# A subtraction of the edge summation moves from VectorE to GpSimd, in the last mixer layer of a graph kernel

## The chip, the cores and the metric

The kernel runs on one core of a Trainium2 chip. The metric is the device time of one execution in microseconds (us), the median of the runs shown. TensorE (PE) multiplies matrices, VectorE (DVE), ScalarE (ACT) and GpSimd (POOL) work element by element, and SyncE (SP) issues transfers. Each engine works through its own queue of instructions in order, and the queues are tied to each other by semaphores. SBUF is the memory on the chip, PSUM the accumulators that TensorE writes.

## The reference

All is f32. There are 6250 nodes with 256 features, 106250 edges with 64 attributes, sorted by target node; `src` is an edge's other node.

```
xn = layernorm(x)
# graph part: mean of the edge attributes by src, then two layers
sums   = segment_sum(edge_attr, src)            # 6250 x 64
counts = segment_sum(ones, src)
h   = relu(concat(xn, sums / max(counts, 1), u[0]) @ W1 + b1)
gnn = h @ W2 + b2
# mixer part: 4 layers on xn
for i in range(4):
    y = y + linear_attention(layernorm(y))      # 8 heads, softmax of queries and keys apart
    y = y + gelu(layernorm(y) @ mW1[i] + mb1[i]) @ mW2[i] + mb2[i]
x = x + gnn + y
# experts: each node goes to one of 32 small two-layer networks
x = x + relu(relu(z @ fW1[e] + fb1[e]) @ fW2[e] + fb2[e])     # z = layernorm(x), e = argmax(z @ rw.T + rb)
```

## The kernel before

The 6250 nodes are 50 tiles of 125, worked on in 25 groups of two. The mixer is run as `passes`: a first pass over the groups for the keys and queries of layer 0 (l = -1), then for each layer l = 0 to 3 steps t = -1 to 24. A step does the perceptron of group t and the attention of group t + 1, and, below layer 3, the keys and queries of the next layer. The order of work is written out by hand for each engine in its own `step` function. Semaphores count the finished instructions.

Products with the perceptron's weights are made of three: a value is split into a high half, rounded to fp32r, and a low half, the difference of value and high half, also fp32r. ScalarE makes the high halves, VectorE the low ones.

Layer 3 has no next layer. In its steps the kernel sums the edge attributes instead, in 153 segments of 1024 edges, six in a step (`seg_turns`). The edges were sorted by `src` in earlier layers, by scatters that GpSimd issues (line 812). One segment n is this:

- SyncE loads its rows into `rows_in[n % 6]` (the first four buffers lie in the tile `staging`), after the low half and `kb` of segment n - 6 are done.
- GpSimd makes `kb` (line 823, 128x8): which node of the tile each edge belongs to.
- VectorE makes `oh` (line 1645, 128x1000): the one-hot matrix, out of `iota_node` and `kb`.
- ScalarE makes the high half of the attributes in `ehl[n % 4]` (line 1045, 128x512), and VectorE the low half (`seg_low`, line 1653, 128x512).
- TensorE multiplies `oh` by `ehl`, 8 products, into PSUM, two turns after VectorE's `oh`.
- VectorE adds PSUM to `agg` (line 1633), and needs for that a tile number, which it loads into registers for three segments at once.

`ehl` and `oh` have four buffers, freed by TensorE (`s_pe`). One turn of VectorE, `seg_turn(n)`, does the low half of segment n - 1, the addition of n - 3 and `oh` of n. In a step of layer 3 VectorE's queue holds:

```
turn 0 | res += down(t-1) | turn 1 | hidh_lo 0 | turn 2 | hidh_lo 1 | attention residual, statistics, ve |
turn 3 | hidh_lo 2 | turn 4 | xh | hidh_lo 3 | turn 5 | h_lo | res += bias
```

`hidh_lo` (line 1448) is the low half of the perceptron's hidden values for one of four chunks; TensorE's `down` waits for it. `xh` (line 1412) is the normalised attention output; TensorE transposes it. It waits for `r`, the root that GpSimd makes from `ve` (line 790, `attention_root`). GpSimd's queue in a step of layer 3 holds `kb` of three segments, the root, `kb` of three more. After the last step the remaining three segments and two turns follow, and then the graph part.

Of the kernel before, what the change touches and what calls it, by code (L numbers as in the profile page):

```python
# [11 lines left out]
ALU = mybir.AluOpType  # L12
# [18 lines left out]
EA = 64  # L31
# [6 lines left out]
ESEGS = ETILES + TILES - 1  # L38
# [19 lines left out]
RIN = 6  # L58
# [57 lines left out]
def build(nc, x, src, edge_attr, u, gW1, gb1, gW2, gb2, Wq, Wk, Wv, Wo, bo, ln1_g, ln1_b, mW1, mb1, mW2, mb2,  # L116
# [9 lines left out]
    with ctx:  # L126
        def sb(name, shape, dt=F32, where=None):
            return (where or ctx).enter_context(nc.sbuf_tensor(name, shape, dt))
# [51 lines left out]
        ehl = [sb(f"ehl{i}", [128, SEGR, 2 * EA + 2], F32R, seg_place) for i in range(4)]  # L180
        rows_in = [staged_rows[:, i * SEGR * ROW:(i + 1) * SEGR * ROW].rearrange("p (r c) -> p r c", r=SEGR) for i in range(4)]
# [162 lines left out]
        def sems(names):  # L344
            return [ctx.enter_context(nc.semaphore(n)) for n in names.split()]
# [44 lines left out]
        s_kb, s_oh, s_hi = sems("s_kb s_oh s_hi")  # L390
        s_lo, s_pe, s_add, s_ones = sems("s_lo s_pe s_add s_ones")
# [45 lines left out]
        def edges_in(n):  # L437

            return ROWS_IN[n % RIN], 16 * (n // RIN + 1)
# [105 lines left out]
        def f32(ap):  # L545
            return ap.bitcast(F32)

        def seg_turns(t):

            return range(SEG_STEP * t, SEG_STEP * (t + 1)) if 0 <= t < GROUPS else ()  # L550
# [195 lines left out]
        def _(pool):  # L746
# [45 lines left out]
            def attention_root(l, g):  # L792
                root(ve1, a_ve, nth(l, g), r1, a_root)

            def forward_root(l, g):
                root(ve2, f_ve, nth(l, g), r2, f_root)

            def key_sum(l, g):
                if l < 1:
                    sum_exponentials(pool, nc.gpsimd, l, g)  # L800

            def scatter(span):
                for i in range(*span):
                    c, j = i // CH, i % CH
                    slot = c % 2
                    if j == 0:
                        pool.wait_ge(pos_ready, placed(c))
                        pool.wait_ge(SCATTERED[slot], 16 * CH * (c // 2))
                        own_step(nc.gpsimd.tensor_copy(stage[:, slot, :, EA], src_f[:, c * CH:(c + 1) * CH]))
                        pool.wait_ge(p_step, own[0])  # L810
                        pool.wait_ge(ATTR[slot], 16 * (c // 2 + 1))
                    nc.gpsimd.indirect_dma_start(  # L812
                        out=edges_sorted, out_offset=bass.IndirectOffsetOnAxis(ap=pos_i[:, i:i + 1], axis=0),
                        in_=stage[:, slot, j, :], in_offset=None).then_inc(SCATTERED[slot], 16)

            def seg_kind(n):
                if n == 0:
                    pool.wait_ge(c_ready, LAYERS)
                    pool.wait_ge(q_out, 16 * ALL)
                pool.wait_ge(*edges_in(n))  # L820
                if n >= 4:
                    pool.wait_ge(s_oh, n - 3)
                nc.gpsimd.tensor_tensor(kb[:, n % 4, :], rows_in[n % RIN][:, :, EA], ekind[:, n:n + 1].to_broadcast((128, SEGR)),  # L823
                                        ALU.subtract).then_inc(s_kb, 1)

            def step(l, t):
                before, after = SCATTER.get((l, t), ((0, 0), (0, 0)))
                if 0 <= l < LAYERS - 1 and t >= 1:
                    forward_root(l, t - 1)
                scatter(before)  # L830
                segs = seg_turns(t) if l == LAYERS - 1 else ()
                for n in segs[0:3]:
                    seg_kind(n)
                if l >= 0 and t + 1 < GROUPS:
                    attention_root(l, t + 1)
                for n in segs[3:]:
                    seg_kind(n)
                if l < LAYERS - 1:
                    for g in WEIGH_AT.get(t, ()):
                        key_sum(l + 1, g)  # L840
                scatter(after)

            def drain(l):
# [7 lines left out]
                scatter(after)  # L851

            passes(step, drain)
            for n in range(SEG_STEP * GROUPS, ESEGS):
                seg_kind(n)


            pool.wait_ge(f_res, ALL)
# [386 lines left out]
        def _(dve):  # L1245
# [376 lines left out]
            def seg_tiles(n, count):  # L1622

                _, tiles = nc.values_load_multi_w_load_instructions(
                    ekind_i[0:1, n:n + count], engines=[mybir.EngineType.DVE], min_val=0, max_val=TILES - 1)
                return tiles

            def seg_add(n, tile):
                o = agg[:, bass.ds(tile, 1), :].rearrange("p a c -> p (a c)")
                dve.wait_ge(s_pe, n + 1)  # L1630
                if n:
                    dve.wait_ge(s_add, n)
                nc.vector.tensor_tensor(o, o, SEG_BANK[n % 2][0:P, 0:2 * EA + 2], ALU.add).then_inc(s_add, 1)

            def seg_prep(n):
                if n == 0:
                    dve.wait_ge(c_ready, LAYERS)
                    dve.wait_ge(q_out, 16 * ALL)
                    for i in range(4):
                        nc.vector.memset(f32(ehl[i][:, :, EA:EA + 2]), 1.0).then_inc(s_ones, 1)  # L1640
                    dve.wait_ge(s_ones, 5)
                dve.wait_ge(s_kb, n + 1)
                if n >= 4:
                    dve.wait_ge(s_pe, n - 3)
                nc.vector.tensor_tensor(oh[n % 4][:, :, :], iota_node[:, :].unsqueeze(1).to_broadcast((128, SEGR, P)),  # L1645
                                        kb[:, n % 4, :].unsqueeze(2).to_broadcast((128, SEGR, P)), ALU.is_equal).then_inc(s_oh, 1)

            def seg_low(n):
                if n >= 4:
                    dve.wait_ge(s_pe, n - 3)  # L1650
                dve.wait_ge(*edges_in(n))
                dve.wait_ge(s_hi, n + 1)
                nc.vector.tensor_tensor(ehl[n % 4][:, :, EA + 2:2 * EA + 2], rows_in[n % RIN][:, :, 0:EA],
                                        f32(ehl[n % 4][:, :, 0:EA]), ALU.subtract).then_inc(s_lo, 1)

            seg_kinds = {}

            def seg_turn(n):
                if 1 <= n <= ESEGS:
                    seg_low(n - 1)  # L1660
                if n >= 3:
                    if n % 3 == 0:
                        seg_kinds.update(zip(range(n - 3, n), seg_tiles(n - 3, 3)))
                    seg_add(n - 3, seg_kinds[n - 3])
                if n < ESEGS:
                    seg_prep(n)
# [34 lines left out]
            def step(l, t):  # L1701
# [7 lines left out]
                for n in segs[0:1]:  # L1709
                    seg_turn(n)  # L1710
# [292 lines left out]
            for i in range(1, FSEGS + 5):  # L2003
                if i - 1 < FSEGS:
                    n = i - 1
# [4 lines left out]
                if i >= 5:  # L2010
                    n = i - 5
# [510 lines left out]
```

## Time and profile before

| | |
|---|---|
| median of 3 runs | 2760.43 us (2760.0 to 2762.88) |
| time of the profiled execution | 2760.43 us |
| its span in the profile | 2757.8 us |
| TensorE busy | 2607.0 us (95%) |
| VectorE busy | 2148.8 us (78%) |
| ScalarE busy | 1600.6 us (58%) |
| GpSimd busy | 1525.1 us (55%) |
| the stage of layer 3 | 1853 to 2344 us: TensorE busy 484.61, VectorE 456.46, GpSimd 67.54 |

A row of an engine's work gives its start, its time, the engine and line, what it writes and reads, and in brackets how long the engine was idle before it and what ended the wait. Busy time is the time in which an instruction was in the engine, held up or not. Two instructions that follow each other directly on VectorE overlap in the rows by some 0.08 us, so that the distance of their starts is shorter than the time of one. The granted clock is TensorE's, 1.00 for 2.4 GHz and 0.50 for 1.2 GHz.

### The profile page before, as it was taken

The page shows a single profiled execution, that of the slowest core. Times are in us where ns is not written, and L with a number is a line of the kernel's source. Part 1 is how long each engine was busy: PE and PEld are TensorE (multiplying, and loading weights), DVE is VectorE, ACT ScalarE, POOL GpSimd, SP SyncE. Part 2 cuts the span into 40 slices and gives each one's busy share as a digit, 9 for nine tenths or more (in the row PEclk, how much of TensorE's full clock was granted, in tenths as well). Part 3 has the DMA queues.
Part 4 walks back from the last instruction along what each step waited for, and adds up shares of the span by engine and source line. Part 5 has one row for each costly group of instructions (what it writes and reads, how often), then busy time and mean ns, then how long its engine had stood idle before and what let it go on. Part 6 is the DMA issues. An engine that isn't in the chain of part 4 may idle for free.

```text
span 2757.8 us, 57795 instructions
## 1 busy us (share of the span) xinstructions
PE 2607.0 (95%) x19601; PEld 2450.6 (89%) x19601; DVE 2148.8 (78%) x5073; ACT 1600.6 (58%) x3127; POOL 1525.1 (55%) x1598
## 2 busy tenths in 40 slices
PE   4888999999999999999899999989999999899698
PEld 2666899999989999999899999979999999899665
DVE  8988677777776777777677777779999999699754
ACT  0545466666645666665466666645545554677375
POOL 2135577777778877777787777741111111056455
PEclk7999999999999999999999999999999999899799
DMA  6011444343233222322422222234333332232252
GB/s 133 30 50 43 124 92 98 82 93 85 52 81 97 62 64 58 68 55 60 108 62 61 67 63 60 53 85 128 99 94 100 94 99 71 63 89 58 62 156 72
DMA packets 281805, 218.66 MB, mean 79 GB/s; under 512 B 171344, under 2 KB 220564, under 8 KB 281515
## 3 DMA queue, kind: packets, MB, share of 16 engines
q1 hardware_dynamic: 230444, 173.33, 24.3%
q0 software_dynamic: 51072, 41.66, 7.5%
q8 instruction: 160, 2.62, 0.4%
q14 instruction: 129, 1.06, 0.1%
HBM read 137.05 MB, written 80.92 MB: 79 GB/s over the span
## 4 chain that ended last, share of the span: by engine, by line
PE 75%; DVE 10%; POOL 7%; issue 5%; DMA 2%; ACT 1%; SPq 0%; DVEq 0%; POOLq 0%; ACTq 0%
PE bank L412 69%; POOL edges_sorted L812 6%; PE bank L2025 5%; DVE scr L1322 2%; PE bank L2493 1%; POOL r L790 1%; DMA queries<-qn 1%; DVE bn_x L1248 1%; DVE kmask L1307 1%; DMA staging<-in_edge_attr 1%; DVE qstat L1555 0%; DVE qstat L1566 0%; DVE xh L1412 0%; DVE kmax L1485 0%; PE bank L2171 0%
## 5 line engine op out<-in xcount | busy, mean ns | idle before, releaser
L812 POOL DMA_INDIRECT edges_sorted<-staging,pos_i x850 | 1074.3, 1264 | 246.5 <-issue 229.8
L953 ACT ACTIVATE hid<-bank,b1p 128x250 f32<-128x250 f32 x800 | 331.6, 466 | 315.9 <-PE bank L412 313.7
L412 PE MATMUL bank<-h_hi,w_hi 128*128 128x250 f32 x1600 | 479.1, 299 | 3.7 <-DVE h_lo L1432 3.5
L412 PE MATMUL bank<-w_hi,hidh_hi 128*125 128x256 f32 x1600 | 470.1, 294 | 0.0
L412 PE MATMUL bank<-w_hi,hidh_lo 128*125 128x256 f32 x1600 | 452.1, 283 | 0.0
L412 PE MATMUL bank<-w_lo,hidh_hi 128*125 128x256 f32 x1600 | 450.8, 282 | 0.0
L412 PE MATMUL bank<-h_hi,w_lo 128*128 128x250 f32 x1600 | 448.5, 280 | 0.0
L412 PE MATMUL bank<-h_lo,w_hi 128*128 128x250 f32 x1600 | 444.9, 278 | 0.0
L1448 DVE TENSOR_TENSOR hidh_lo<-hid,hidh_hi 128x500 fp32r<-128x500 f32 x400 | 270.5, 677 | 177.6 <-ACT hidh_hi L959 171.3
L790 POOL TENSOR_TENSOR r<-ve,minus_half 125x2 f32<-125x2 f32 x175 | 145.7, 832 | 466.6 <-DVE ve L1408 464.0
L959 ACT CAST hidh_hi<-hid 128x500 fp32r<-128x500 f32 x400 | 243.8, 610 | 122.8 <-PE bank L412 116.4
L412 PEld LDWEIGHTS bank<-h_hi,w_hi 128*128 128x128 f32 x1600 | 304.1, 190 | 8.2 <-DVE h_lo L1432 5.6
L412 PEld LDWEIGHTS bank<-h_lo,w_hi 128*128 128x128 f32 x1600 | 305.2, 191 | 1.9
L412 PEld LDWEIGHTS bank<-w_hi,hidh_hi 128*125 128x125 f32 x1600 | 299.3, 187 | 6.0 <-DVE hidh_lo L1448 3.8
L412 PEld LDWEIGHTS bank<-h_hi,w_lo 128*128 128x128 f32 x1600 | 301.7, 189 | 0.0
L412 PEld LDWEIGHTS bank<-w_lo,hidh_hi 128*125 128x125 f32 x1600 | 298.9, 187 | 2.1
L412 PEld LDWEIGHTS bank<-w_hi,hidh_lo 128*125 128x125 f32 x1600 | 298.4, 186 | 0.0
L966 ACT COPY qT<-bank 128x500 f32<-128x500 f32 x100 | 57.7, 577 | 247.8 <-PE bank L2025 247.8
L412 PE MATMUL bank<-xh,ek 125*128 125x256 f32 x800 | 195.2, 390 | 6.7 <-DVE acc L1545 4.1
L412 PE MATMUL bank<-mmat,qT 128*125 128x256 f32 x800 | 190.0, 380 | 3.6 <-issue 3.6
L1645 DVE TENSOR_TENSOR oh<-iota_node,kb 128x1000 fp32r<-128x1000 f32 x153 | 181.7, 1188 | 1.6 <-POOL kb L823 1.5
L412 PE MATMUL bank<-wqk_hi,h_hi 128*125 128x256 f32 x600 | 170.5, 284 | 3.4 <-DVE h_lo L1474 3.4
(300 smaller groups left out, 6453.8 us busy)
## 6 DMA issues: line engine op xcount, KB each, us to landing
staging<-edges_sorted SPq DMA_DIRECT2D x103, 260.0 KB, 2.7
staging<-in_edge_attr SPq DMA_DIRECT2D x50, 531.2 KB
queries<-qn SPq DMA_DIRECT2D x100, 250.0 KB
qin<-queries SPq DMA_DIRECT2D x100, 250.0 KB
edges_sorted<-staging,pos_i POOLq DMA_INDIRECT x850, 3.5
rows_in<-edges_sorted SPq DMA_DIRECT2D x50, 260.0 KB, 2.7
yin<-tokens_sorted SPq DMA_DIRECT2D x80, 130.0 KB, 2.2
tokens_sorted<-tri SPq DMA_DIRECT2D x40, 256.0 KB
```

The costliest lines, as they stand in the source:

```text
L412: return nc.tensor.matmul(o, left, right, start=start, stop=stop, skip_group_check=True)
L790: nc.gpsimd.tensor_tensor(o[:, :], ve[:, :], minus_half[:, :], ALU.pow).then_inc(done, 1)
L812: nc.gpsimd.indirect_dma_start(out=edges_sorted, out_offset=bass.IndirectOffsetOnAxis(ap=pos_i[:, i:i + 1], axis=0), in_=stage[:, slot, j, ...
L953: a = nc.scalar.activation(hid[c % 2][:, j, :], chunks(PH[c % 2])[:, j, :], ACT.Gelu, bias=b1p[:, 2 * c + j:2 * c + j + 1])
L959: nc.scalar.copy(hidh[c % 2][0][:, :, :], hid[c % 2][:, :, :]).then_inc(f_hi, 1)
L966: nc.scalar.copy(qT[:, :, :], chunks(PQT)).then_inc(q_copied, 1)
L1248: nc.vector.bn_stats(st[:, t, :], res_row(t)).then_inc(v_step, 1)
L1307: nc.vector.tensor_scalar(kmask[k % MASKS][:, 0:ECOL], kind16[:, :], float(k), None, ALU.is_equal).then_inc(e_mask, 1)
L1322: nc.vector.copy_predicated(pos_f[:, part], mask.bitcast(U16), PH[u % 2][0:P, 0:width]).then_inc(e_acc, 1)
L1448: nc.vector.tensor_tensor(hidh[c % 2][1][:, :, :], hid[c % 2][:, :, :], f32(hidh[c % 2][0][:, :, :]), ALU.subtract).then_inc(f_lo, 1)
L1645: nc.vector.tensor_tensor(oh[n % 4][:, :, :], iota_node[:, :].unsqueeze(1).to_broadcast((128, SEGR, P)), kb[:, n % 4, :].unsqueeze(2).to_b ...
L2025: a = nc.tensor.transpose(o[0:128, c, j * n:(j + 1) * n], i[:, j, c * 128:(c + 1) * 128], ident[0:n, 0:n])
```

## The change

The low half of the edge attributes is made by GpSimd. GpSimd's `seg_kind` becomes `seg_low`: after `kb` of segment n it waits for TensorE to have freed the buffer and for ScalarE's high half of segment n, and then does the subtraction with the same operands as VectorE did. VectorE's `seg_low` and its call in `seg_turn` go. The order of everything else stays. The semaphore `s_lo`, on which TensorE's product and the loads wait, is now raised by GpSimd.

```
@@ GpSimd @@
-            def seg_kind(n):
+            def seg_low(n):
...
                 nc.gpsimd.tensor_tensor(kb[:, n % 4, :], rows_in[n % RIN][:, :, EA], ekind[:, n:n + 1].to_broadcast((128, SEGR)),
                                         ALU.subtract).then_inc(s_kb, 1)
+                if n >= 4:
+                    pool.wait_ge(s_pe, n - 3)
+                pool.wait_ge(s_hi, n + 1)
+                nc.gpsimd.tensor_tensor(ehl[n % 4][:, :, EA + 2:2 * EA + 2], rows_in[n % RIN][:, :, 0:EA],
+                                        f32(ehl[n % 4][:, :, 0:EA]), ALU.subtract).then_inc(s_lo, 1)
@@ its three callers @@
-                    seg_kind(n)
+                    seg_low(n)
@@ VectorE @@
-            def seg_low(n):
-                if n >= 4:
-                    dve.wait_ge(s_pe, n - 3)
-                dve.wait_ge(*edges_in(n))
-                dve.wait_ge(s_hi, n + 1)
-                nc.vector.tensor_tensor(ehl[n % 4][:, :, EA + 2:2 * EA + 2], rows_in[n % RIN][:, :, 0:EA],
-                                        f32(ehl[n % 4][:, :, 0:EA]), ALU.subtract).then_inc(s_lo, 1)
...
             def seg_turn(n):
-                if 1 <= n <= ESEGS:
-                    seg_low(n - 1)
                 if n >= 3:
```

## Rows read from the trace of the kernel before

**Rows 1.** The page, part 1: busy time, share, instructions.

```profile
PE 2607.0 (95%) x19601; PEld 2450.6 (89%) x19601; DVE 2148.8 (78%) x5073; ACT 1600.6 (58%) x3127; POOL 1525.1 (55%) x1598
```

**Rows 2.** Busy time of each engine in one step of layer 3.

```profile
core 0: us, PE busy (x) PEld busy (x) DVE busy (x) ACT busy (x) POOL busy (x), PEclk, DMA share, GB/s
...
2144.40:2163.80 19.40, 19.40 (x162) 18.96 (x162) 18.16 (x34) 10.05 (x21) 2.52 (x7) 1.00 0.36 98
```

**Rows 3.** Waits from 1880 to 2310: total us, times, longest.

```profile
DVE agg L1633 <- issue: 24.9, 21, 1.5
...
PEld bank L412 <- DVE hidh_lo L1448: 3.6, 21, 0.2
```

**Rows 4.** VectorE in order of time, one step of layer 3.

```profile
2144.80 0.68 DVE L1653 TENSOR_TENSOR ehl<-rows_in,ehl 128x512 fp32r<-128x512 f32 x1
2145.40 0.27 DVE L1633 TENSOR_TENSOR agg<-agg,bank 125x130 f32 x1
...
2148.11 1.18 DVE L1645 TENSOR_TENSOR oh<-iota_node,kb 128x1000 fp32r<-128x1000 f32 x1
...
2154.09 0.17 DVE L1408 TENSOR_SCALAR ve<-mv 125x2 f32<-125x2 f32 x1
...
2156.04 0.29 DVE L1633 TENSOR_TENSOR agg<-agg,bank 125x130 f32 x1 [1.14 <-issue]
...
2159.87 0.72 DVE L1412 TENSOR_SCALAR xh<-res,mv,r 125x256 f32<-125x256 f32 x2
```

**Rows 5.** Two lines by themselves: ns least, median, most; first and last start.

```profile
L1653 DVE TENSOR_TENSOR ehl<-staging,ehl x103: 674/682/697, 1855.7 to 2340.6; 128x512 fp32r<-128x512 f32 x103
...
L572 POOL TENSOR_TENSOR es<-es,ek x18: 1262/1268/1288, 113.0 to 296.7; 125x512 f32<-125x512 f32 x18
```

**Rows 6.** ScalarE in order of time, high halves of the same step.

```profile
2144.46 0.62 ACT L1045 CAST ehl<-staging 128x512 fp32r<-128x512 f32 x1
...
2147.65 0.62 ACT L1045 CAST ehl<-staging 128x512 fp32r<-128x512 f32 x1
...
2149.92 0.62 ACT L1045 CAST ehl<-staging 128x512 fp32r<-128x512 f32 x1
```

**Rows 7.** VectorE and GpSimd side by side, key stage and layer 0.

```profile
112.80 0.64 DVE L1322 COPY_PREDICATED scr<-kmask,bank 125x426 f32<-125x426 uint16 x1
...
112.98 1.27 POOL L572 TENSOR_TENSOR es<-es,ek 125x512 f32<-125x512 f32 x1 [6.91 <-ACT ek L1008]
...
269.26 1.27 POOL L572 TENSOR_TENSOR es<-es,ek 125x512 f32<-125x512 f32 x1 [2.43 <-ACT ek L1008]
...
269.70 1.37 DVE L1485 TENSOR_TENSOR kmax<-kmax,kr 125x512 f32<-125x512 f32 x1
...
441.84 0.86 DVE L1412 TENSOR_SCALAR xh<-res,mv,r 125x256 f32<-125x256 f32 x2
```

**Rows 8.** GpSimd in order of time, layer 3: root and `kb`.

```profile
1844.50 0.72 POOL L790 TENSOR_TENSOR r<-ve,minus_half 125x2 f32<-125x2 f32 x1 [12.37 <-DVE ve L1408]
1854.28 0.20 POOL L823 TENSOR_TENSOR kb<-staging,ekind 128x8 f32<-128x8 f32 x1 [9.05 <-DMA staging<-edges_sorted]
...
1865.98 0.51 POOL L823 TENSOR_TENSOR kb<-staging,ekind 128x8 f32<-128x8 f32 x1 [1.72 <-DVE oh L1645]
...
2154.34 1.11 POOL L790 TENSOR_TENSOR r<-ve,minus_half 125x2 f32<-125x2 f32 x1 [13.42 <-DVE ve L1408]
...
2324.51 1.11 POOL L823 TENSOR_TENSOR kb<-rows_in,ekind 128x8 f32<-128x8 f32 x1 [2.31 <-DVE oh L1645]
...
2332.02 0.51 POOL L823 TENSOR_TENSOR kb<-staging,ekind 128x8 f32<-128x8 f32 x1 [1.39 <-DVE oh L1645]
```

**Rows 9.** TensorE's first product of the stage, and two stretches with its clock.

```profile
1856.53 1.28 PE L412 MATMUL bank<-ehl,oh 128*125 128x130 f32 x5 [3.65 <-DVE ehl L1653]
...
60.00:100.00 40.00, 33.47 (x158) 24.38 (x157) 33.48 (x77) 24.31 (x47) 13.18 (x2) 0.95 0.07 20
...
1853.00:1863.00 10.00, 6.47 (x32) 6.50 (x33) 8.26 (x16) 5.16 (x11) 2.44 (x4) 0.66 0.80 227
```

**Rows 10.** VectorE, the first `oh` of the stage.

```profile
1854.58 1.20 DVE L1645 TENSOR_TENSOR oh<-iota_node,kb 128x1000 fp32r<-128x1000 f32 x1 [1.54 <-POOL kb L823]
```

More of the change, by code:

```diff
@@ L836, in step @@
                 for n in segs[3:]:
-                    seg_kind(n)
+                    seg_low(n)
                 if l < LAYERS - 1:
@@ L854, in _ @@
             for n in range(SEG_STEP * GROUPS, ESEGS):
-                seg_kind(n)
+                seg_low(n)
             pool.wait_ge(f_res, ALL)
```

## The prediction

> **What bounds the kernel now.** I went through the page, then the stretches, the waits, the order of time of one step, and last the places where VectorE and GpSimd meet.
>
> The engine shares say that TensorE is busy 95% of the span and VectorE 78% [rows 1]. That is an average over stages, so I looked for the stage that the diff touches. The edge summation runs inside layer 3, from 1853 to 2344 us. In one step of it [rows 2] TensorE is busy for all 19.40 us, VectorE for 18.16, ScalarE for 10.05 and GpSimd for 2.5. So there are two candidates, and the waits decide between them [rows 3]. VectorE's only idle time of any size is 24.9 us in 21 steps put down to "issue". It never runs dry. TensorE waits for VectorE's `hidh_lo` 21 times, up to 0.2 us each (3.6 us in all). The order of time shows why [rows 4]: VectorE's instructions follow each other start on end for the whole step. The idle stretch of 1.14 us before the fourth `agg` is the register load for the next three tiles. VectorE paces this stage at 19.40 us, and TensorE stands only 3.6/21 = 0.17 us below it: its own pace would be about 19.2 us. GpSimd is idle most of the time, but is last in one place: `kb` needs it for each `oh`.
>
> **What the change takes from VectorE.** One `seg_low` per segment, 153 in all. Its row has 0.68 us [rows 5], but a start-to-start distance in a full queue of 0.60 us (2144.80 to 2145.40) [rows 4]. Six a step are 3.6 us: VectorE's own chain falls to 19.4 - 3.6 = 15.8 us. The most that this can bring is TensorE's margin, 0.2 us in each of 24 steps, so 5 us. VectorE's other work isn't touched, and the wait that stood in front of `seg_low` goes with it.
>
> **What it adds to GpSimd.** No row shows this subtraction on GpSimd. The nearest is `es` on the same engine, 125x512 f32 with two inputs: 1.27 us [rows 5]. I take 1.27. The output is fp32r and one input has a row distance of 130, which may make it dearer. Nothing suggests that it is cheaper. GpSimd then has 6 x 1.27 + 2.5 = 10.1 us a step, half of its time. By throughput it would be hidden.
>
> **What stands behind it in the queue.** GpSimd now does `kb` n, low n, `kb` n+1. Low n waits for ScalarE's `ehl` n, so `kb` n+1, `oh` n+1 on VectorE and all that VectorE has behind it wait too. Before, `kb` ran up to three segments ahead. In the step that starts on TensorE at 2143.36, ScalarE ends its first three halves at 1.7, 4.9 and 7.2 us [rows 6]. Adding 1.27 and the `kb` of 0.2, `kb` 1 comes at 3.2 and `kb` 2 at about 6.4 us. VectorE reached `oh` 1 at 4.75 (2148.11) [rows 4] and `oh` 2 2.5 us later. So this order alone costs nothing. The root of the next group's variance stands behind low 2, which would be done at about 8.5, before `ve` is there at 10.9 (2154.09 + 0.17) [rows 4]. The row loads wait for the low half of six segments back, almost a step earlier: no cost.
>
> **What the two engines cost each other.** This decides. In the key stage GpSimd's 1.27 us addition meets VectorE's work [rows 7]. `kmax` (both inputs in SBUF, the size of `seg_low`, 0.68) starts at 269.70, takes 1.37 us, and ends 0.54 after GpSimd's end at 270.53. `xh` in layer 0, beside a scatter of GpSimd, takes 0.86 in place of 0.72 [rows 4, 7]. But the masked copy out of PSUM at 112.80 takes 0.64 and ends while GpSimd goes on to 114.25. The other way round [rows 8], `kb` takes 0.51 or 1.11 us in place of 0.20 when it asks just after `hidh_lo` has begun, and ends with one or two of VectorE's instructions; the root takes 1.11 beside a `seg_low` for 0.72 alone. So an instruction of VectorE with both inputs in SBUF and one of GpSimd exclude each other for their whole length. In layer 3 that holds for `oh`, `hidh_lo`, the bias addition and, by its row, `xh`. It doesn't for `agg`, both residuals, `h_lo` and the statistics.
>
> Before, GpSimd held this path for small things. Now it holds it 1.27 us six times a step. A low half that has waited ends 1.11 us after VectorE's instruction (as the root: 0.16 less than alone); the held one ends 0.55 later [rows 7], so at 1.66 and not at 0.60. Price: 1.06. `kb` behind it (0.16) adds up to 0.12 where `oh` comes next, and free instructions between take their length off. Walked through one step by these prices:
> - low 0 comes behind `oh` 0, with `res` and `agg` (0.8 us) as cover, then `kb` 1: 0.58
> - low 1 behind `hidh_lo` 0, then `kb` 2: 1.18
> - low 2 behind `oh` 2, holding `hidh_lo` 1: 1.06
> - low 3 after root and `kb` 3, partly under the register load of 1.14: 0.70
> - low 4 behind `oh` 4, holding `xh`: 1.06
> - low 5 behind `hidh_lo` 2 or 3, with `agg` as cover: 0.86
>
> Sum 5.4 us, a step of 15.8 + 5.4 = 21.2. That takes it that GpSimd gets the path at the first change of VectorE's instructions. In 24 steps `kb` did (0.51), in 3 cases it lost and waited for the next one too (1.11) [rows 8]. A ninth less makes 4.8 and 20.6 us. I take the middle, 20.9 us, +1.5 in each of 24 steps = +36 us.
>
> The Trainium skill ("SBUF — State Buffer", section "Who interferes with whom") calls the pair an exclusive lock, where issue order decides who blocks. By strict order of arrival GpSimd would always get in at the first change: 21.2 us and +44 in 24 steps. The three `kb` of 1.11 us disagree with it, so the sum stays lower.
>
> **Ends of the stage.** Start: `oh` 0 holds the path to 1855.78 [rows 10], so low 0 ends at 1856.9. TensorE, which waits for it, began at 1856.53 [rows 9]: about +0.5 us. It waits 3.65 us here already, and its clock falls to 0.66 on average in that stretch; this is the same after. Tail: without the perceptron a turn of VectorE is 1.91 us (`seg_low` 0.60, `agg` 0.20, `oh` 1.11). Now `oh`, low and `kb` follow each other, about 2.5: +0.6 in five turns, +3.
>
> **Sum.** 36 + 0.5 + 3 = about +40. The profiled execution took 2760.43 us (2757.8 of them span), which is also the median of the three: 2800 us.
>
> **Bounds.** Dearest: each low half costs the 1.18 of the worst place, 7.1 a step, 22.9 us, +84, with the ends +88: 2848. About the same comes out by the walk if the operation takes 1.6 us in place of 1.27 (5.4 + 6 x 0.33 = 7.4). Cheapest: all hidden, TensorE's 19.2: 2756. A gain beyond that is excluded, as TensorE has no more idle time.
>
> **Rivals.**
> - Hidden, the other side. GpSimd mostly loses the path and gets it under `res`, `agg`, `h_lo`, the statistics and the register load, together 5.3 us a step. It decides where VectorE loses less than 19.2 - 15.8 = 3.4 us of the 5.4 walked. For: GpSimd has 9 us to spare, the walk loses only 2 us too much, and a low half that comes just behind `hidh_lo` 1 costs nothing. Against: ScalarE's halves 1, 2 and 4 come when dense work is ahead, and 24 of 27 waits ended at the first change. Time 2756 to 2762.
> - Full price: as in the bounds, 2825 to 2850. `hidh_lo` 3 and `xh` stand closest ahead of TensorE; if they are held in the same step, TensorE loses both times. For: `xh` consists of two instructions and can be held twice. Against: while TensorE waits, VectorE catches up.
> - Clock. Around the 3.65 us without work TensorE fell to the lower of its two levels, 1.2 GHz: 0.66 of the clock over 10 us, some 3 us lost. If gaps of 1 to 2 us brought that on in each step, it would cost another 72 us: about 2870. Against: the granted clock was 0.95 with TensorE busy 33.5 of 40 us in the key stage [rows 9].
>
> **How the numbers follow.** Contention as walked (2775 to 2825) 0.55. Full price 0.13. Hidden 0.29. Clock 0.03. What a measurement of this kernel can tell from no change is 0.2%, 5.5 us. The hidden case lies just at this bound: 0.12 of it faster, 0.17 the same. Slower 0.71. The range takes the hidden case in, as it holds more than 2 in 10, and leaves out the clock and the last of the full price: 2755 to 2845. The likeliest case's own range is 2775 to 2825.
>
> **What would show it.** Right: steps of 20.5 to 21.3 us between TensorE's query transposes; the low half on GpSimd from 1.27 up to 2.4 us; `oh`, `hidh_lo` and `xh` with mean times above those of before (1.19, 0.67 and 0.40); waits of TensorE for `hidh_lo` and `xh` of over 1 us a step; layers 0 to 2 unchanged. Wrong: a step of 19.2 to 19.4 with VectorE idle for 2 us or more, or VectorE's instructions at their old lengths while GpSimd runs beside them.

## The result and the profile after

| | before | after |
|---|---|---|
| median of the runs, us | 2761.65 (2760.0 to 2767.98, 4 runs) | 2808.67 (2806.68 to 2810.98, 4 runs) |
| ratio to before | | 1.0168, 95% interval 1.0153 to 1.0183 |
| profiled execution, us | 2760.43, span 2757.8 | 2808.5, span 2806.5 |
| `oh` 0 to the next `oh` 0, layer 3, median of 24 | 19.41 us | 20.95 us |

The change made the kernel 47 us slower. The forecast was +40, with a step of 20.9 us between bounds of 20.6 and 21.2.

In the page of after, part 1, VectorE has 153 instructions fewer [rows 1], but only 8.5 us less busy time where 153 x 0.68 = 104 us were taken out. GpSimd has 153 more and 222.8 us more. TensorE's count is the same.

```profile
PE 2623.6 (93%) x19601; PEld 2462.4 (88%) x19601; DVE 2140.3 (76%) x4920; ACT 1600.6 (57%) x3127; POOL 1747.9 (62%) x1751
```

The busy times of two steps of layer 3, with the columns of [rows 2], and below them the ten microseconds in which the stage begins, as in [rows 9]:

```profile
2109.20:2130.30 21.10, 19.76 (x163) 19.03 (x161) 17.66 (x28) 10.05 (x20) 10.61 (x13) 1.00 0.33 91
2195.66:2216.61 20.95, 19.70 (x163) 19.03 (x162) 17.67 (x29) 10.06 (x21) 11.42 (x13) 1.00 0.32 90
...
1853.00:1863.00 10.00, 5.83 (x28) 5.39 (x27) 7.15 (x10) 4.65 (x10) 6.14 (x6) 0.69 0.75 210
```

TensorE, busy for the whole step before, now stands still for 1.34 us of the first, and no engine is busy all the time. That is how work looks that two engines do in turns: neither is full, and the wait list has to say who stands where. The granted clock is 1.00 in both steps, so what they lose is no clock effect; five other steps of the stage do lose time to the clock, and come further down. From 100 to 1850 us, layers 0 to 2, TensorE is busy for 1689.71 us after and 1689.62 before: the loss is in layer 3 alone.

The waits from 1881 to 2355 us (total, times, longest), to be held against [rows 3]:

```profile
POOL ehl L828 <- ACT ehl L1050: 160.9, 88, 4.9
...
DVE oh L1650 <- POOL kb L823: 37.9, 45, 1.3
DVE agg L1638 <- issue: 37.3, 22, 2.0
...
PEld bank L412 <- DVE hidh_lo L1453: 26.4, 25, 1.2
...
PEld bank L2020 <- DVE xh L1417: 10.3, 22, 0.5
```

TensorE's wait for `hidh_lo` (in the rows of its weight loads, PEld) went from 3.6 to 26.4 us, and that for `xh` from 0.4 to 10.3 us: 1.7 us a step together. New on VectorE is the wait for `kb`, twice a step (45 times). The one put down to "issue" grew from 24.9 to 37.3, though nothing was added there. It comes up again below.

VectorE in order of time in one step (that of 21.10 us), with the instructions that lost time and the one that shows what was not touched:

```profile
2110.20 1.18 DVE L1650 TENSOR_TENSOR oh<-iota_node,kb 128x1000 fp32r<-128x1000 f32 x1
2111.31 0.67 DVE L1460 TENSOR_TENSOR res<-res,bank 125x512 f32<-125x512 f32 x1
...
2112.64 1.20 DVE L1650 TENSOR_TENSOR oh<-iota_node,kb 128x1000 fp32r<-128x1000 f32 x1 [0.46 <-POOL kb L823]
...
2115.68 1.20 DVE L1650 TENSOR_TENSOR oh<-iota_node,kb 128x1000 fp32r<-128x1000 f32 x1 [1.04 <-POOL kb L823]
2116.80 1.68 DVE L1453 TENSOR_TENSOR hidh_lo<-hid,hidh_hi 128x500 fp32r<-128x500 f32 x1
...
2120.18 0.17 DVE L1413 TENSOR_SCALAR ve<-mv 125x2 f32<-125x2 f32 x1
2122.02 0.29 DVE L1638 TENSOR_TENSOR agg<-agg,bank 125x130 f32 x1 [1.67 <-issue]
2122.47 1.21 DVE L1650 TENSOR_TENSOR oh<-iota_node,kb 128x1000 fp32r<-128x1000 f32 x1 [0.17 <-issue]
...
2125.50 1.60 DVE L1417 TENSOR_SCALAR xh<-res,mv,r 125x256 f32<-125x256 f32 x2
2127.03 1.66 DVE L1453 TENSOR_TENSOR hidh_lo<-hid,hidh_hi 128x500 fp32r<-128x500 f32 x1
```

And GpSimd's six low halves in the same step:

```profile
2111.04 1.41 POOL L828 TENSOR_TENSOR ehl<-staging,ehl 128x512 fp32r<-128x512 f32 x1 [3.39 <-ACT ehl L1050]
...
2114.22 1.27 POOL L828 TENSOR_TENSOR ehl<-staging,ehl 128x512 fp32r<-128x512 f32 x1 [1.61 <-ACT ehl L1050]
...
2116.49 1.45 POOL L828 TENSOR_TENSOR ehl<-staging,ehl 128x512 fp32r<-128x512 f32 x1 [0.84 <-ACT ehl L1050]
...
2121.26 1.21 POOL L828 TENSOR_TENSOR ehl<-staging,ehl 128x512 fp32r<-128x512 f32 x1
...
2124.79 1.84 POOL L828 TENSOR_TENSOR ehl<-rows_in,ehl 128x512 fp32r<-128x512 f32 x1 [2.16 <-ACT ehl L1050]
...
2126.80 1.34 POOL L828 TENSOR_TENSOR ehl<-rows_in,ehl 128x512 fp32r<-128x512 f32 x1
```

Lay one list over the other. Low 2 ends at 2116.49 + 1.45 = 2117.94, and `hidh_lo`, which started at 2116.80 and takes 0.67 alone, ends at 2118.48, 0.54 later. Low 4 ends at 2126.63, and `xh` ends 0.47 later. Low 5 ends at 2128.14, and `hidh_lo` 0.55 later. That is what `kmax` in the key stage showed once, 0.54 [rows 7]; now it comes three times a step. The residual at 2111.31, with one input from PSUM, runs wholly beside low 0 (2111.04 to 2112.45) and has its old length.

From `oh` to `oh`, the six turns took 2.51, 2.50, 5.63, 2.52, 3.15 and 3.10 us before, and 2.44, 3.04, 6.79, 1.92, 4.41 and 2.50 in this step. The differences are -0.07, +0.54, +1.16, -0.60, +1.26 and -0.60: +1.69 us. This step is one of three that took 21.1 to 21.2 us; most took 20.92 to 20.96, with 6.53 and 2.01 us in the third and fourth turn, and so lost 1.53. Five took 22.4 us and more, with a longer first and second turn (3.37 and 3.60 us in the one that starts at 2002.05). In them TensorE's clock had just fallen:

```profile
1985.00:2000.00 15.00, 13.73 (x111) 13.11 (x110) 12.19 (x20) 6.99 (x15) 9.77 (x11) 1.00 0.29 84
2000.50:2003.00 2.50, 2.50 (x14) 2.50 (x14) 2.50 (x5) 0.23 (x1) 0.00 (x0) 0.50 0.23 80
```

```profile
1997.91 0.65 PE L2020 MATMUL bank<-ident,xh 125*128 125x125 f32 x4 [0.34 <-DVE xh L1417]
1999.49 0.38 PE L412 MATMUL bank<-w_hi,hidh_hi 128*125 128x256 f32 x1 [0.93 <-DVE hidh_lo L1453]
...
2001.06 0.42 PE L412 MATMUL bank<-w_hi,hidh_hi 128*125 128x256 f32 x1
```

Right behind the two gaps of 0.34 and 0.93 us that VectorE's held instructions open, TensorE works at 0.50, the lower of its two levels, for some 3 us, and VectorE's next `agg` and `hidh_lo` wait (0.32 and 0.37 us). Such a step is 1.47 us longer. Before, the granted clock was 1.00 from 1870 to 2330 us. The same two gaps stand in the steps that kept the clock, so what decides which steps lose it stays open. In experiment 8, with TensorE idle for 2 us of every 20, none did.

The last `agg` of the stage is 48.6 us later (2343.73 before, 2392.33 now). The first `oh` comes 1.1 us later; the 24 steps take 44.8 us more, of which 24 x 1.53 = 36.7 are the steps as such, 5 x 1.47 = 7.4 the clock, and 0.7 a rest; what follows the last step's `oh` takes 2.7 us more. The two ends in rows:

```profile
1858.08 1.91 PE L412 MATMUL bank<-ehl,oh 128*125 128x130 f32 x8 [4.17 <-POOL ehl L828]
```

```profile
2382.66 2.15 DVE L1650 TENSOR_TENSOR oh<-iota_node,kb 128x1000 fp32r<-128x1000 f32 x1
```

TensorE's first product of the stage starts 1.55 us later than in [rows 9]. In the tail the last four `oh` are held (2.13 to 2.18 us), and a turn between them takes 2.27 to 2.31 us, not 1.91.

### The profile page after: what moved, and what is told of

Same layout as the page of the kernel before. It is cut to its first block, busy times and chain, and to the rows that moved or that the text cites. A ratio compares the mean times of both kernels' runs of the same rounds, so it can differ in the third digit from the quotient of the medians.

```text
span 2806.5 us, 57791 instructions
## 1 busy us (share of the span) xinstructions
PE 2623.6 (93%) x19601; PEld 2462.4 (88%) x19601; DVE 2140.3 (76%) x4920; ACT 1600.6 (57%) x3127; POOL 1747.9 (62%) x1751
## 3 DMA queue, kind: packets, MB, share of 16 engines
q14 instruction: 129, 1.06, 0.1%
## 4 chain that ended last, share of the span: by engine, by line
PE 66%; DVE 16%; issue 7%; POOL 7%; ACT 2%; DVEq 1%; DMA 1%; SPq 0%; POOLq 0%; ACTq 0%
PE bank L412 60%; POOL edges_sorted L812 5%; PE bank L2020 4%; DVE hidh_lo L1453 3%; DVE xh L1417 2%; DVE scr L1327 2%; DVE oh L1650 1%; PE bank L2488 1%; DVEq L1629 1%; POOL ehl L828 1%; DVE bn L1408 1%; DMA queries<-qn 1%; DVE bn_x L1253 1%; DVE res L1425 1%; POOL r L790 1%
## 5 line engine op out<-in xcount | busy, mean ns | idle before, releaser
L1453 DVE TENSOR_TENSOR hidh_lo<-hid,hidh_hi 128x500 fp32r<-128x500 f32 x400 | 319.7, 800 | 179.5 <-ACT hidh_hi L964 173.0
L790 POOL TENSOR_TENSOR r<-ve,minus_half 125x2 f32<-125x2 f32 x175 | 135.1, 772 | 217.1 <-DVE ve L1413 214.5
L828 POOL TENSOR_TENSOR ehl<-staging,ehl 128x512 fp32r<-128x512 f32 x103 | 137.6, 1336 | 148.5 <-ACT ehl L1050 136.2
L1650 DVE TENSOR_TENSOR oh<-iota_node,kb 128x1000 fp32r<-128x1000 f32 x153 | 190.3, 1244 | 43.5 <-POOL kb L823 43.3
```

The costliest lines, as they stand in the source:

```text
L790: nc.gpsimd.tensor_tensor(o[:, :], ve[:, :], minus_half[:, :], ALU.pow).then_inc(done, 1)
L828: nc.gpsimd.tensor_tensor(ehl[n % 4][:, :, EA + 2:2 * EA + 2], rows_in[n % RIN][:, :, 0:EA], f32(ehl[n % 4][:, :, 0:EA]), ALU.subtract).th ...
L1453: nc.vector.tensor_tensor(hidh[c % 2][1][:, :, :], hid[c % 2][:, :, :], f32(hidh[c % 2][0][:, :, :]), ALU.subtract).then_inc(f_lo, 1)
```

## The experiments

Each has its edit as a diff against the kernel that the text names, and its time against runs of the kernel before on the same chip: 2761.24 us (first four), 2761.15 (next four), 2762.24 (last three).

### 1. The subtraction left out on both engines

Against after. It leaves the low half out (its columns are zero), so its output isn't the reference's. The wait for ScalarE and the order of GpSimd's queue stay as they are.

```diff
...
                 if n >= 4:
                     pool.wait_ge(s_pe, n - 3)
                 pool.wait_ge(s_hi, n + 1)
-                nc.gpsimd.tensor_tensor(ehl[n % 4][:, :, EA + 2:2 * EA + 2], rows_in[n % RIN][:, :, 0:EA],
-                                        f32(ehl[n % 4][:, :, 0:EA]), ALU.subtract).then_inc(s_lo, 1)
+                nc.gpsimd.memset(f32(ehl[n % 4][:, 0, EA + 2:EA + 3]), 0.0).then_inc(s_lo, 1)
```

> The low half of the attributes is left out on both engines (its columns are zero); GpSimd writes one word in its place, so the order of the queues and all waits stay as after the change. Theory (VectorE's chain falls by 3.1 to 3.6 us a step, TensorE's own pace is then the bound at about 19.2 us a step): 2755 to 2758 us. Rival 1 (the slowdown comes from the order of GpSimd's queue, kb behind a wait for ScalarE, and not from the length of the operation): the steps stay above 20 us, 2780 to 2808 us. Rival 2 (TensorE is not near its own bound, and VectorE alone paced the stage): steps of 16 to 18 us, below 2730 us.

2750.21 us (2748.66 to 2752.45), ratio 0.9954 (0.9938 to 0.9971). One step:

```profile
2102.03:2121.09 19.06, 19.06 (x162) 18.83 (x161) 15.01 (x29) 10.05 (x20) 4.00 (x13) 1.00 0.36 100
```

So the new waits and the new order cost nothing by themselves; it takes the subtraction. TensorE is busy all 19.06 us of this step and waits neither for `hidh_lo` nor for `xh`: this is its own pace, and I had taken it for 19.2. VectorE's busy time, 15.01 us here and 17.66 in after, says how much of the time it was merely held: 2.65 us a step.

### 2. As long on GpSimd, but only written

Against after. The low half is left out again: its columns are zeroed twice.

```diff
-                nc.gpsimd.tensor_tensor(ehl[n % 4][:, :, EA + 2:2 * EA + 2], rows_in[n % RIN][:, :, 0:EA],
-                                        f32(ehl[n % 4][:, :, 0:EA]), ALU.subtract).then_inc(s_lo, 1)
+                own_step(nc.gpsimd.memset(f32(ehl[n % 4][:, :, EA + 2:2 * EA + 2]), 0.0))
+                pool.wait_ge(p_step, own[0])
+                nc.gpsimd.memset(f32(ehl[n % 4][:, :, EA + 2:2 * EA + 2]), 0.0).then_inc(s_lo, 1)
```

> The low half is left out (its columns are zero); in its place GpSimd writes the same tile twice, one after the other, about as long as the subtraction, but it reads nothing. Same queue, same waits. Theory A (what VectorE's instructions with two inputs in SBUF and GpSimd share is the reading side): oh and hidh_lo keep 1.19 and 0.68 us, a step of 19.2 to 19.6 us, 2756 to 2766 us. Theory B (any instruction of GpSimd shuts out VectorE's, whatever it does): hidh_lo up to 1.7 us as after the change, 2795 to 2808 us. If only the xh instruction is held, that shows in its row (1.6 us for two) and costs under 1 us a step.

2749.74 us (2749.51 to 2751.73), ratio 0.9955 (0.9939 to 0.9972), a step of 19.07 us. GpSimd writes for 2 x 0.53 us while VectorE's `hidh_lo`, with both inputs in SBUF, runs at its old length:

```profile
2125.55 0.53 POOL L828 MEMSET ehl<- 128x512 f32 x1 [0.99 <-ACT ehl L1051]
...
2125.71 0.67 DVE L1454 TENSOR_TENSOR hidh_lo<-hid,hidh_hi 128x500 fp32r<-128x500 f32 x1
```

`oh` still waits for `kb`, up to 0.94 us, and nobody minds. A late `kb` alone doesn't cost the time, nor does GpSimd's being busy for 1.1 us. What the two engines share is on the reading side. The Trainium skill says this too ("SBUF — State Buffer", section "Who interferes with whom"): a VectorE instruction with two SBUF inputs contends with a GpSimd instruction that reads SBUF, and not with one that only writes it. The trace agrees: 0.67 us beside the writing, 1.66 and 1.68 beside the reading.

### 3. `kb` two segments ahead of the low half

Against after: the order of GpSimd's queue as loose as before, the subtraction kept.

```diff
-            def seg_low(n):
+            def seg_kind(n):
...
+            def seg_low(n):
+                if n == 0:
+                    seg_kind(0)
+                    seg_kind(1)
+                if n + 2 < ESEGS:
+                    seg_kind(n + 2)
```

> As after the change, but GpSimd makes kb two segments ahead of the low half, so that no oh waits for kb behind a low half. If the waits for kb (0.46 and 1.04 us in each step after the change) are a cost of the order alone, they vanish and nothing takes their place: 1.5 us in each of 24 steps less, about 2772 us. If they are the exclusion in another form (the path is taken either way), oh is held in the low half's place: 2798 to 2812 us. I expect in between, nearer to the second: 2795 us.

2786.42 us (2785.28 to 2792.74), ratio 1.0091 (1.0072 to 1.0111): 22 us of the 47 come back, in steps of mostly 20.47 us. `oh` waits for `kb` no longer, and is held instead. Four instructions of one step:

```profile
2125.74 1.40 DVE L1657 TENSOR_TENSOR oh<-iota_node,kb 128x1000 fp32r<-128x1000 f32 x1
...
2128.01 2.08 DVE L1657 TENSOR_TENSOR oh<-iota_node,kb 128x1000 fp32r<-128x1000 f32 x1
...
2135.53 1.67 DVE L1460 TENSOR_TENSOR hidh_lo<-hid,hidh_hi 128x500 fp32r<-128x500 f32 x1
...
2138.43 1.69 DVE L1424 TENSOR_SCALAR xh<-res,mv,r 125x256 f32<-125x256 f32 x2
```

The order does cost something, then, but only with the subtraction in it. Of the loss over TensorE's own pace, 58 us, 22 go with the order and 36 stay without it. Not all of the 22 are waits for `kb`: the usual step is 0.47 us shorter (20.47 for 20.94), 11 us in 24, and the clock fell in one step and not in five, some 6 us more. The rest isn't placed.

### 4. The low half on both engines

Against after: GpSimd's subtraction as it is, and VectorE's back as well, behind it.

```diff
-                                        f32(ehl[n % 4][:, :, 0:EA]), ALU.subtract).then_inc(s_lo, 1)
+                                        f32(ehl[n % 4][:, :, 0:EA]), ALU.subtract).then_inc(s_twice, 1)
...
+            def seg_low(n):
+                dve.wait_ge(s_twice, n + 1)
+                nc.vector.tensor_tensor(ehl[n % 4][:, :, EA + 2:2 * EA + 2], rows_in[n % RIN][:, :, 0:EA],
+                                        f32(ehl[n % 4][:, :, 0:EA]), ALU.subtract).then_inc(s_lo, 1)
...
             def seg_turn(n):
+                if 1 <= n <= ESEGS:
+                    seg_low(n - 1)
```

> As after the change, and VectorE does the low half once more behind GpSimd, as it did before. If VectorE's time and GpSimd's held path add up in series on VectorE (theory), the step grows by the 3.1 to 3.6 us that were taken away: 24.2 to 24.7 us a step, 2882 to 2895 us. If the slowdown was a matter of waits with slack behind them, the added instructions fill the waits: under 2840 us.

2883.92 us (2882.23 to 2885.3), ratio 1.0437 (1.0419 to 1.0454), steps of 24.1 to 24.9 us. The shortest are 3.2 us longer than the usual 20.94 of after, near the 3.1 that the move had saved VectorE. The granted clock is 0.91 in most stretches of 20 us here, and 0.74 in the worst, so that a part of the 75 us may be the clock's; how much isn't shown. That VectorE's subtraction costs again what it used to shows what paces layer 3 in after: still VectorE, with its holds in it, and not GpSimd's 10.6 us.

### 5. Before, with one load of six tile numbers a step

After 1 the question was what else stands between before and TensorE's pace. The stall before the fourth `agg` [rows 4] is the load of three tile numbers. Against before: it is taken away from there, and the load in turn 0 is made one of six.

```diff
-                    if n % 3 == 0:
-                        seg_kinds.update(zip(range(n - 3, n), seg_tiles(n - 3, 3)))
+                    if n == 3 or n % 6 == 0:
+                        m = 3 if n == 3 else min(6, ESEGS - (n - 3))
+                        seg_kinds.update(zip(range(n - 3, n - 3 + m), seg_tiles(n - 3, m)))
```

> The kernel before, nothing moved; VectorE loads the tile numbers of six segments in turn 0 of a step, where its work is still queued, in place of three in turn 0 and three in turn 3, where it waits idle for 1.14 us. If VectorE's chain (19.40 us) is what paced the stage before, it falls below TensorE's own 19.06 us (measured with the low half left out): 24 x 0.34 = 8 us less, 2750 to 2755 us. If the longer load is exposed in turn 0: 2758 to 2765 us. If TensorE paced the stage, no change.

2771.94 us (2769.33 to 2775.73), ratio 1.0034 (1.0021 to 1.0047): a miss. The stall of 1.15 us is gone from turn 3, and two others took its place:

```profile
2113.13 0.29 DVE L1633 TENSOR_TENSOR agg<-agg,bank 125x130 f32 x1 [0.90 <-issue]
...
2123.39 1.20 DVE L1645 TENSOR_TENSOR oh<-iota_node,kb 128x1000 fp32r<-128x1000 f32 x1 [0.56 <-POOL kb L823]
```

The longer load is no longer covered in turn 0 (0.90 us), and `oh` 3, no longer delayed by a load, comes before GpSimd has done the root and `kb` 3: 0.84 us after its `agg` and not 0.20. 0.90 + 0.64 - 1.15 = +0.39 us, and the step is 19.79 us, +0.38.

### 6. Only the first low half of a step moved

Against before: one subtraction in six goes to GpSimd, the one whose cover I had counted as the best (residual and `agg` behind `oh` 0).

```diff
-                if 1 <= n <= ESEGS:
+                if 1 <= n <= ESEGS and (n - 1) % SEG_STEP:
...
+            def seg_first(n):
+                pool.wait_ge(s_hi, n + 1)
+                nc.gpsimd.tensor_tensor(ehl[n % 4][:, :, EA + 2:2 * EA + 2], rows_in[n % RIN][:, :, 0:EA],
+                                        f32(ehl[n % 4][:, :, 0:EA]), ALU.subtract).then_inc(s_first, 1)
...
```

> The kernel before, with only the low half of the first of the six segments of a step on GpSimd, behind kb of the third, so that no kb waits for it. It is held by oh 0 and then lies beside the residual and agg, which don't share its path. VectorE saves 0.60 us and loses up to 0.3 (as oh 1 in the third experiment, 1.40 for 1.19): its chain is about 19.0 us, TensorE's pace 19.06: 24 x 0.3 = 7 us less, 2752 to 2756 us. If each low half on GpSimd costs VectorE 1.06 us wherever it lies: 24 x 0.46 = 11 us more, 2772 us.

2768.45 us (2762.78 to 2771.66), ratio 1.0023 (1.0014 to 1.0033): a miss. Here ScalarE's half is ready before VectorE reaches `oh` 0, and low 0 starts 0.43 us ahead of it; in after it starts 0.84 us behind.

```profile
2113.02 1.37 POOL L832 TENSOR_TENSOR ehl<-staging,ehl 128x512 fp32r<-128x512 f32 x1 [4.25 <-ACT ehl L1058]
```

```profile
2113.45 1.99 DVE L1658 TENSOR_TENSOR oh<-iota_node,kb 128x1000 fp32r<-128x1000 f32 x1
```

`oh` takes 1.99 us in place of 1.19. Held for 0.80, with 0.60 saved, the step is 0.2 us longer, 5 us in 24 steps. A microsecond or so between ScalarE and VectorE decides who is held.

### 7. After, with half the columns

Against after. It leaves out half of the low half (those columns are zero); the subtraction on GpSimd takes 0.69 us alone.

```diff
...
-                nc.gpsimd.tensor_tensor(ehl[n % 4][:, :, EA + 2:2 * EA + 2], rows_in[n % RIN][:, :, 0:EA],
-                                        f32(ehl[n % 4][:, :, 0:EA]), ALU.subtract).then_inc(s_lo, 1)
+                nc.gpsimd.tensor_tensor(ehl[n % 4][:, :, EA + 2:EA + 2 + EA // 2], rows_in[n % RIN][:, :, 0:EA // 2],
+                                        f32(ehl[n % 4][:, :, 0:EA // 2]), ALU.subtract).then_inc(s_lo, 1)
```

> As after the change, but GpSimd makes only half of the columns of each low half (the other half is left out and stays zero), some 0.7 us in place of 1.27. The price of a held instruction is the operation's length less 0.2: 0.5 in place of 1.06 us, four or five times a step. VectorE's chain: 21.1 - 5 x 0.57 = 18.3 us, below TensorE's 19.06: 2750 to 2756 us, nothing left of the slowdown. If the loss goes by the number of meetings (locking and unlocking) and not by length: 2795 to 2808 us.

2748.73 us (2748.24 to 2754.18), ratio 0.9953 (0.9936 to 0.997), a step of 19.07 us. VectorE is still held, but for 0.5 us at a time:

```profile
2114.01 1.17 DVE L1457 TENSOR_TENSOR hidh_lo<-hid,hidh_hi 128x500 fp32r<-128x500 f32 x1
...
2118.49 1.67 DVE L1654 TENSOR_TENSOR oh<-iota_node,kb 128x1000 fp32r<-128x1000 f32 x1 [0.55 <-POOL kb L823]
```

This is the rival "hidden" with its condition met: VectorE loses less than it saves plus TensorE's margin, and the whole loss is gone, not half of it.

### 8. After, with one load of six tile numbers

The edit of 5 on after, to see whether the load hides some of the loss.

```diff
-                    if n % 3 == 0:
-                        seg_kinds.update(zip(range(n - 3, n), seg_tiles(n - 3, 3)))
+                    if n == 3 or n % 6 == 0:
+                        m = 3 if n == 3 else min(6, ESEGS - (n - 3))
+                        seg_kinds.update(zip(range(n - 3, n - 3 + m), seg_tiles(n - 3, m)))
```

> As after the change, with the tile numbers of six segments loaded in turn 0. In turn 3 the load of 1.84 us behind ve covered the low half of the fourth segment. Without the load, VectorE's chain loses its idle time, but the root, kb and the low half on GpSimd (0.7 + 0.2 + 1.2 us) stand in the same place ahead of oh 3. So I expect little: 2800 to 2808 us. If load and low half weren't one behind the other's cover: 24 x 1.6 = 38 us less, 2770 us.

2827.92 us (2825.67 to 2830.12), ratio 1.0233 (1.0216 to 1.025), 19 us more than after, with steps near 22 us. In turn 0 the load now stands open:

```profile
2123.62 0.29 DVE L1638 TENSOR_TENSOR agg<-agg,bank 125x130 f32 x1 [1.65 <-issue]
```

In turn 3, where it used to be, VectorE arrives earlier and is held instead (`oh` 3 takes 2.17 us). The load had been cover for GpSimd's root, `kb` 3 and low 3. It was too many changes at once for a clean price of the load.

### 9. Only the second low half moved, and timed

Against before: one subtraction in six on GpSimd, and it waits for `hidh_lo` 1, so that it falls beside the residual and the statistics, which have one input in SBUF each.

```diff
+            def seg_second(n):
+                pool.wait_ge(s_hi, n + 1)
+                pool.wait_ge(f_lo, min(4 * nth(LAYERS - 1, n // SEG_STEP) + 2, 4 * ALL))
+                nc.gpsimd.tensor_tensor(ehl[n % 4][:, :, EA + 2:2 * EA + 2], rows_in[n % RIN][:, :, 0:EA],
+                                        f32(ehl[n % 4][:, :, 0:EA]), ALU.subtract).then_inc(s_second, 1)
...
-                if 1 <= n <= ESEGS:
+                if 1 <= n <= ESEGS and (n - 1) % SEG_STEP != 1:
```

> The kernel before, with only the low half of the second of the six segments on GpSimd, and there behind a wait for VectorE's second hidh_lo, so that it runs beside the attention residual (one input in PSUM) and the statistics (one input), 1.8 us that don't share GpSimd's path. Theory: no instruction of VectorE is held, VectorE's chain is 19.4 - 0.6 = 18.8 us, TensorE's 19.06 becomes the bound: 24 x 0.34 = 8 us less, 2750 to 2756 us, and the row of the low half is 1.27 us with VectorE's rows at their old lengths. Rival (the price is there wherever it lies, as with the first segment, where the step became 19.6): 2765 us or more.

2755.13 us (2749.08 to 2761.78), ratio 0.9971 (0.9959 to 0.9983), a step of 19.07 us. Neither engine notices the other:

```profile
2117.45 1.20 POOL L834 TENSOR_TENSOR ehl<-staging,ehl 128x512 fp32r<-128x512 f32 x1 [11.27 <-DVE hidh_lo L1463]
```

```profile
2116.63 0.67 DVE L1463 TENSOR_TENSOR hidh_lo<-hid,hidh_hi 128x500 fp32r<-128x500 f32 x1
2117.22 0.68 DVE L1435 TENSOR_TENSOR res<-res,bank 125x512 f32<-125x512 f32 x1
2117.93 0.76 DVE L1418 BATCH_NORM_STATS2 bn<-res 125x6 f32<-125x256 f32 x2
```

So it is the neighbour that sets the price of the same 1.2 us: nothing here, 0.8 in 6, about 1.0 beside `hidh_lo` in after. The single runs spread over 13 us. The profiled one is the slowest of them (2761.78 us), 11 us behind that of experiment 10, and 6.9 of the 11 were there before layer 3 began (the `ve` ahead of it starts at 1852.88, and at 1846.00 there), where the kernels are the same. Why stays open.

### 10. The second load of tile numbers moved

Against before, with no work moved between engines: the load of turn 3, which stands behind `ve` with nothing queued ahead of it, goes behind `oh` of turn 1.

```diff
                 if n >= 3:
-                    if n % 3 == 0:
+                    if n == 3 or n % 6 == 0:
                         seg_kinds.update(zip(range(n - 3, n), seg_tiles(n - 3, 3)))
                     seg_add(n - 3, seg_kinds[n - 3])
                 if n < ESEGS:
                     seg_prep(n)
+                if n > 3 and n % 6 == 1:
+                    seg_kinds.update(zip(range(n - 1, n + 2), seg_tiles(n - 1, 3)))
```

> The kernel before, nothing moved between engines; the second load of tile numbers stands behind oh of turn 1, where VectorE has work queued, in place of ahead of agg of turn 3. It frees 1.14 us in turn 3, of which oh 3 then waits 0.56 for kb 3 behind GpSimd's root (as in the fifth experiment). If nothing of the load is exposed in turn 1: VectorE's chain 18.8 us, 2750 to 2756 us. If it is exposed as the load of six was (0.9 us): 2765 to 2772 us.

2748.88 us (2748.8 to 2750.76), ratio 0.9953 (0.9939 to 0.9966): 13 us faster than before and 60 faster than after. The `agg` of turn 3 no longer waits for the load, and VectorE, 18.22 us busy as before, has slack enough for the `kb` behind it:

```profile
2113.42 0.28 DVE L1633 TENSOR_TENSOR agg<-agg,bank 125x130 f32 x1
2114.27 1.20 DVE L1645 TENSOR_TENSOR oh<-iota_node,kb 128x1000 fp32r<-128x1000 f32 x1 [0.56 <-POOL kb L823]
```

The usual step is 19.07 us, TensorE's pace from experiment 1. From the first `oh` of the stage to its last `agg` the traces give 489.2 us before and 481.1 here: 8 us, as 24 x 0.35 says. Where the other 5 of the 13 us between the medians lie isn't shown.

### 11. 9 and 10 together

Both diffs, against before.

> The two edits above together. TensorE's pace of 19.06 us a step is the bound of both, so nothing comes on top: 2748 to 2755 us. If the second edit exposes its load, this takes the sum of both on VectorE's chain.

2754.84 us (2750.22 to 2757.37), ratio 0.9971 (0.9963 to 0.998). The step is 19.07 us: once TensorE sets the pace, relieving VectorE brings nothing more, and this version is 6 us behind 10. In the profiled executions it is 4.4 us behind: 2.0 of them are there before layer 3 begins, 1.5 come in the tail behind the last step.

## Why the prediction came out as it did

**VectorE paces layer 3: held.** The step became shorter when VectorE's work was taken away (1), longer when it was added to (4), and TensorE's waits went to `hidh_lo` and `xh` as named.

**TensorE's own pace of 19.2: wrong, 19.06.** I took its pace from the waits in the list, 3.6 us over 21 steps. Small stalls hide in its busy time: for 162 instructions it is busy 19.40 us in [rows 2] and 19.06 in experiment 1. The true margin was 0.35 a step, not 0.17. So "the most that this can bring is 5 us" was too little (8 by the steps, 11 to 13 by the medians), and the rival "hidden" would have ended at 2750, faster and not level. The likeliest case didn't rest on it.

**Saved 3.6 us: wrong, 3.1.** Five of the six subtractions saved 0.60. The one ahead of the fourth `agg` lay under the load of tile numbers. From `ve` to that `agg` it was 1.95 us with the subtraction [rows 4] and is 1.84 without (2120.18 to 2122.02), so it saved 0.11. That is why the wait put down to "issue" grew: the same load, with less on top of it. I had used this load as cover for low 3, and not seen that it already covered low 2.

**1.27 us on GpSimd: a little too dear, 1.20.** Where it meets nothing that holds it, as in experiment 9, it takes 1.20, a little less than `es`. The median of all of them in after is 1.28, but that is a mix with those that waited for VectorE:

```profile
L828 POOL TENSOR_TENSOR ehl<-staging,ehl x103: 1178/1277/1972, 1856.0 to 2387.1; 128x512 fp32r<-128x512 f32 x103
```

```profile
L834 POOL TENSOR_TENSOR ehl<-staging,ehl x26: 1189/1200/2123, 1868.8 to 2337.1; 128x512 fp32r<-128x512 f32 x26
```

**Exclusion, 1.06 for one held: held,** in mechanism (2, 7, 9) and nearly in size: 1.00 and 0.99 for the two `hidh_lo`, 0.89 for `xh`. I had put it for any instruction of GpSimd; it is a matter of reading, not of any work there.

**The walk through the step.** Expected and measured, in the step shown: low 0 0.58 and 0.53; low 1 1.18 and 1.13; low 2 1.06 and 1.00; low 3 0.70 and 0.25 (0.1 in the usual step); low 4 1.06 and 0.89; low 5 0.86 and 0.99. The sum is 4.8 and not 5.4, and 4.6 in the usual step. The largest miss is low 3: root, `kb` 3 and low 3 came nearly wholly under the load. Low 5 was out of place: it came straight behind low 4 and held `hidh_lo` 3, without the cover of `agg` that I gave it. The two misses in the sum, 0.5 too much saved and 0.8 too much lost, nearly cancel: 15.8 + 5.4 = 21.2 was walked, 16.3 + 4.6 = 20.9 is the usual step.

**The discount to 20.9: right in number, by luck.** I took off 0.3 us because `kb` had lost the path in 3 of 27 cases. In the step shown, each low half that waited got in at the first change of VectorE's instructions, so that reason is not what made the step 20.94 and not 21.2; the two misses above leave it there. The 36.7 us of the steps against my 36 speak for the mechanism, and not for the sum that led there. (By strict order of arrival the sum is 24 x 1.8 = 43 us, where I wrote 44.)

**"This order alone costs nothing": right as put (1), and incomplete.** With the subtraction in the queue, 22 us go with the order (3). The walk had the waits in it, as the `kb` behind low 0 and low 1; the part that came by the clock it hadn't.

**Ends.** +0.5 was forecast for the start and +1.55 measured. Of the difference, 1.0 was there before the stage: the `ve` ahead of it starts at 1845.28, and at 1844.25 before, where nothing was changed. The low half itself cost the forecast 0.5. For the tail I had +3, in five turns of 2.5 us; it is +2.7 (some turns take 2.3, others 2.9 to 3.0).

**Clock: wrong, a term put at nothing.** As a rival I gave it 0.03, with a fall in every step and 72 us. It came in five of the 24 steps, behind the gaps that the exclusion itself opens, and cost 7.4 us. It is the whole distance between the forecast 40 and the measured 47: steps, start and tail without it are 41 us. The row that I had held against it, 0.95 with TensorE busy for 33.5 of 40 us [rows 9], was itself not 1.00.

**Full price: not met.** `hidh_lo` 3 and `xh` were held in the same step, as this rival asked. But VectorE catches up in turns 3 and 5, which are 0.60 shorter each.

## What to carry to other kernels

Before work goes to an idle engine, look at what stands beside it on the engine it leaves: beside VectorE's instructions with two SBUF inputs, and beside `xh`, a reading GpSimd instruction was paid for a second time on VectorE; beside the residual from PSUM and the statistics it was free. Time the move by a wait if it has to fall there (experiment 9), and add up what VectorE loses against what it saves and TensorE's margin: half the length took away the whole loss (7). The gaps that held instructions opened on TensorE also cost clock here, so look at the granted clock of every step and not of one. And ask first whether the engine that sets the pace also stands idle: here a register load in the wrong turn cost all that could be had, and moving it brought 13 us where moving the work lost 47.

## What the runs showed of the hardware

- A GpSimd instruction that only writes SBUF doesn't hold VectorE: `hidh_lo` 0.67 us beside a memset, 1.66 to 1.68 beside a subtraction.
- The load of three tile numbers onto VectorE leaves it idle for 1.67 us when it stands behind a finished instruction, and for nothing visible when VectorE has dense work queued ahead of it (experiment 10). One of six leaves 0.90 us open in the same place where one of three leaves none.
- `xh`, a tensor-scalar instruction with one tensor input from SBUF and two columns of scalars (`mv`, `r`), is held as those with two tensor inputs are: 1.60 us for its pair in place of 0.72.
- The same gaps on TensorE (0.34 and 0.93 us in a step) were followed by the lower clock level in five of 24 steps and by nothing in the others.
